# Folded query weights of the second attention made in the orientation in which they are used

## The diff under test

`fold_m` swaps the roles of its operands, so that M comes out transposed: 128 x 128 weights from `w_kc_q`, of which W_qr's 64 columns stream past. `fold_a` swaps them too: blocks of Wq of 128 x 128 are the weights and 64 columns of M' stream past, 16 matmuls instead of 4. Both transposes, their copies and the buffer `mT_sb` go. The second pair's A gets a buffer of its own, `a_alt`, where `aT_sb` stood. Six fold steps of a pair become three, and the counts of `f` and `fe` follow.

```diff
-        mT_sb = pl1.put("mT_sb", [P, K])
         m_sb = pl1.put("m_sb", [P, 2 * R])
...
         aT_sb = pa.put("aT_sb", [P, D])
+        a_alt = Plan(nc, pa.at - 4 * D, pa.at).put("a_alt", [P, KC, P])
+        a_w = (a_sb, a_alt)
...
             def fold_m(hg, u):
...
-                for c in range(QC):
-                    for j in range(2):
-                        mm = nc.tensor.matmul(PS[j * R:(j + 1) * R, fold_bank(u, 0, hg == g0), 0:K], wc_h[j][:, WC_R + c * R:WC_R + (c + 1) * R],
-                                              wc_h[j][:, WC_C + c * K:WC_C + (c + 1) * K], start=c == 0, stop=c == QC - 1)
+                for j in range(2):
+                    for c in range(QC):
+                        mm = nc.tensor.matmul(PS[:, fold_bank(u, 0, hg == g0), j * R:(j + 1) * R], wc_h[j][:, WC_C + c * K:WC_C + (c + 1) * K],
+                                              wc_h[j][:, WC_R + c * R:WC_R + (c + 1) * R], start=c == 0, stop=c == QC - 1)
                 mm.then_inc(sem(f"{p}_f"), 1)
-
-            def fold_mt(hg, u):
-                fold_done(hg, u, 1)
-                nc.tensor.transpose(PS[:, fold_bank(u, 1, hg == g0), 0:P], mT_sb[:, :], ident).then_inc(sem(f"{p}_f"), 1)
 
             def fold_a(hg, u):
...
                 for nh in range(2):
-                    for j in range(2):
-                        mm = nc.tensor.matmul(PS[j * R:(j + 1) * R, fold_bank(u, 2 + nh), :], m_sb[:, j * R:(j + 1) * R],
-                                              wq_h[j][:, nh * 512:(nh + 1) * 512], start=True, stop=True)
+                    for c in range(4):
+                        for j in range(2):
+                            cc, to = 4 * nh + c, c * P + j * R
+                            mm = nc.tensor.matmul(PS[:, fold_bank(u, 1 + nh), to:to + R], wq_h[j][:, cc * P:(cc + 1) * P],
+                                                  m_sb[:, j * R:(j + 1) * R], start=True, stop=True)
                     mm.then_inc(sem(f"{p}_f"), 1)
 
-            def fold_at(hg, u):
-                for nh in range(2):
-                    fold_done(hg, u, 3 + nh)
-                    for c in range(4):
-                        cc = 4 * nh + c
-                        mm = nc.tensor.transpose(PS[:, fold_bank(u, 4 + nh), c * P:(c + 1) * P], aT_sb[:, cc * P:(cc + 1) * P], ident)
-                    mm.then_inc(sem(f"{p}_f"), 1)
-
             def q_r1(hg, u, half, cs=range(KC)):
...
-                    mm = nc.tensor.matmul(PS[:, 6 + half, 0:HALF], a_sb[:, c, :],
+                    mm = nc.tensor.matmul(PS[:, 6 + half, 0:HALF], a_w[u][:, c, :],
...
                     else:
-                        pe.wait_ge(sem(f"{p}_fe"), 12 * (hg - g0) + 6)
+                        pe.wait_ge(sem(f"{p}_fe"), 6 * (hg - g0) + 3)
                         fold_m(hg, 1)
                         q_r1(hg, 0, 0)
-                        fold_mt(hg, 1)
+                        fold_a(hg, 1)
                         q_r1(hg, 0, 1)
-                        fold_a(hg, 1)
                         keys(hg, 0, 0)
-                        fold_at(hg, 1)
                         keys(hg, 0, 1)
...
                 values(hg, B - 2, 0)
-                if more and ly == 1:
-                    fold_mt(hg + 1, 0)
                 spread(B - 1)
...
                     fold_a(hg + 1, 0)
                 values(hg, B - 2, 1)
                 values(hg, B - 1, 0)
-                if more and ly == 1:
-                    fold_at(hg + 1, 0)
                 softmax_sum(hg, B - 1)
...
                         q_r1(g0, 0, 0, range(0, KC // 2))
-                        fold_mt(g0, 1)
+                        fold_a(g0, 1)
                         q_r1(g0, 0, 0, range(KC // 2, KC))
-                        fold_a(g0, 1)
...
-                dst, cols = ((mT_sb[:, :], K), (m_sb[:, :], P), (aT_sb[:, 0:512], 512), (aT_sb[:, 512:D], 512),
-                             (a_sb[:, 0:4, :].rearrange("p c r -> p (c r)"), 512),
-                             (a_sb[:, 4:KC, :].rearrange("p c r -> p (c r)"), 512))[n]
+                dst, cols = ((m_sb[:, :], P), (a_w[u][:, 0:4, :].rearrange("p c r -> p (c r)"), 512),
+                             (a_w[u][:, 4:KC, :].rearrange("p c r -> p (c r)"), 512))[n]
```

More of the change, by code:

```diff
@@ L650, in second_pair @@
             def second_pair(hg):
-                sp.wait_ge(sem(f"{p}_f"), 12 * (hg - g0) + 4)
+                sp.wait_ge(sem(f"{p}_f"), 6 * (hg - g0) + 3)
                 for a in range(2):
@@ L692, in body @@
                     for a in range(2, 2 if last else HA):
-                        sp.wait_ge(sem(f"{p}_f"), 12 * (hg - g0) + 10)
+                        sp.wait_ge(sem(f"{p}_f"), 6 * (hg - g0) + 6)
                         head_c(HA * hg + a + 2, a % 2)
@@ L770, in fold_bank @@
         def fold_bank(u, n, first=False):
-            if first and u == 1 and n < 2:
-                return 2 + n
-            return ((1, 0, 1, 0, 1, 0), (0, 1, 4, 5, 4, 5))[u][n]
+            if first and u == 1 and n == 0:
+                return 2
+            return ((1, 0, 1), (0, 4, 5))[u][n]
         def burst_after(k):
@@ L858, in fold_done @@
             def fold_done(hg, u, n):
-                pe.wait_ge(sem(f"{p}_fe"), 12 * (hg - g0) + 6 * u + n)
+                pe.wait_ge(sem(f"{p}_fe"), 6 * (hg - g0) + 3 * u + n)
             def fold_m(hg, u):
@@ L878, in fold_a @@
                     pe.wait_ge(sem(f"{p}_wq{j}"), 32 * hg + 16 * (u + 1))
-                fold_done(hg, u, 2)
+                fold_done(hg, u, 1)
                 if u == 1 and hg > g0:
@@ L898, in q_r1 @@
                 if half == 0 and cs[0] == 0:
-                    fold_done(hg, u, 6)
+                    fold_done(hg, u, 3)
                 if u:
@@ L981, in fold_all @@
                 fold_m(hg, u)
-                fold_mt(hg, u)
                 fold_a(hg, u)
-                fold_at(hg, u)
             def body(hg, first=False):
@@ L1146, in att_tensor @@
                 keys(g0, 0, 1, first=True)
-                pe.wait_ge(sem(f"{p}_fe"), 6)
+                pe.wait_ge(sem(f"{p}_fe"), 3)
             if "between" in parts:
@@ L1175, in fold @@
             def fold(hg, u, n):
-                dst, cols = ((mT_sb[:, :], K), (m_sb[:, :], P), (aT_sb[:, 0:512], 512), (aT_sb[:, 512:D], 512),
-                             (a_sb[:, 0:4, :].rearrange("p c r -> p (c r)"), 512),
-                             (a_sb[:, 4:KC, :].rearrange("p c r -> p (c r)"), 512))[n]
+                dst, cols = ((m_sb[:, :], P), (a_w[u][:, 0:4, :].rearrange("p c r -> p (c r)"), 512),
+                             (a_w[u][:, 4:KC, :].rearrange("p c r -> p (c r)"), 512))[n]
                 src = PS[:, fold_bank(u, n, hg == g0), 0:cols]
-                copy(dst, src, "f", 12 * (hg - g0) + 6 * u + n + 1, "fe")
+                copy(dst, src, "f", 6 * (hg - g0) + 3 * u + n + 1, "fe")
             def c_qr1(hg, u, half):
@@ L1220, in body @@
                         c_qr1(hg, 0, 1)
-                        for n in range(4, 6):
-                            fold(hg, 1, n)
                     else:
@@ L1225, in body @@
                         c_qr1(hg, 0, 0)
-                        fold(hg, 1, 1)
+                        for n in range(1, 3):
+                            fold(hg, 1, n)
                         c_qr1(hg, 0, 1)
-                        for n in range(2, 4):
-                            fold(hg, 1, n)
                         c_key(hg, 0, 0)
-                        for n in range(4, 6):
-                            fold(hg, 1, n)
                         c_key(hg, 0, 1)
@@ L1270, in body @@
                             absolute(hg, 3 * st + w)
-                    if st == B - 1 and more and ly == 1:
-                        for n in range(1, 4):
-                            fold(hg + 1, 0, n)
                     if late:
@@ L1295, in between @@
                     fold(g0, 1, 0)
-                    fold(g0, 1, 1)
                     lo, hi = LN_SETS["a1"][1]
@@ L1305, in att_scalar @@
                 eng.wait_ge(sem("m_fin"), 1)
-                for n in range(6):
+                for n in range(3):
                     fold(g0, 0, n)
@@ L2151, in ffn_sync @@
         def ffn_sync(sp):
-            sp.wait_ge(sem("a_f"), 12 * HG)
+            sp.wait_ge(sem("a_f"), 6 * HG)
             sp.wait_ge(sem("ab_done"), 24 * HG)
```

## The computation

```python
q_hk = (hidden_q @ Wq.T).reshape(b, s, H, K)          # H, K = 16, 128; hidden_q is layernorm(x)
q_big = jnp.einsum('bshk,hkq->bshq', q_hk, w_kc_q)    # q: 768
...
q_r = jnp.einsum('bshq,hqr->bhsr', q_big, W_qr)       # r: 64
k_r = jnp.einsum('bld,hdr->bhlr', kv_rope, W_kr)
scores = jnp.einsum('bhsr,bhlr->bhsl', q_r, k_r)
attn = jax.nn.softmax(scores, axis=-1)
ctx_c = jnp.einsum('bhsl,bld->bhsd', attn, kv_rope)
ctx_lat = jnp.einsum('bhsd,hkd->bshk', ctx_c, w_kc_kv)
out = ctx_lat.reshape(b, s, H * K) @ Wo.T
```

## Where the time went without the edit

| | |
|---|---|
| median of 3 runs | 3514.7 us (3514.16 to 3515.28) |
| span of the profiled execution | 3510.7 us |
| TensorE matmuls busy (PE) | 3428.3 us, 98% |
| TensorE weight loads (PEld) | 1797.5 us, 51% |
| VectorE (DVE), ScalarE (ACT), GpSimd (POOL) | 47%, 25%, 21% |
| mean granted TensorE clock | 0.993 of full speed |
| chain of work that ended last | PE 84%, DMA 7%, DVE 3%, ACT 1% |

### Profiler output for the unedited kernel

The page is one execution under the profiler, slowest core; times in us unless marked ns, Lnnn a source line. Parts: engine busy times, 40 slices in busy tenths (PEclk is TensorE's granted clock), DMA queues, the critical chain, the costliest instruction groups (busy, mean ns, idle before and its releaser), DMA issues.

```text
span 3510.7 us, 43050 instructions
## 1 busy us (share of the span) xinstructions
PE 3428.3 (98%) x16460; PEld 1797.5 (51%) x16461; DVE 1636.3 (47%) x1981; ACT 863.9 (25%) x1256; POOL 737.8 (21%) x706
## 2 busy tenths in 40 slices
PE   7999999999999889999999999999999999999999
PEld 4565565566456433333333346556565564554554
DVE  8763464565456441111111147446255365661651
ACT  2330131032023211111111125335153252220110
POOL 4200500410220012212222211000000002880860
PEclk9999999999999989999999999999999999999999
DMA  7631131132124196899888975446355251430420
GB/s 219 228 103 47 61 95 47 68 100 65 49 60 132 60 375 209 302 380 313 295 300 300 366 256 173 129 137 181 102 161 151 87 159 55 151 136 3 159 90 38
DMA packets 93172, 556.63 MB, mean 159 GB/s; under 512 B 11304, under 2 KB 11440, under 8 KB 74992
## 3 DMA queue, kind: packets, MB, share of 16 engines
q1 hardware_dynamic: 58432, 445.28, 35.7%
q0 software_dynamic: 31392, 93.76, 10.3%
q10 hardware_dynamic: 3216, 15.68, 1.6%
HBM read 517.62 MB, written 40.71 MB: 159 GB/s over the span
## 4 chain that ended last, share of the span: by engine, by line
PE 84%; DMA 7%; DVE 3%; ACT 1%; issue 1%; SPq 0%; POOL 0%; POOLq 0%; DVEq 0%; ACTq 0%
PE PS L968 15%; PE PS L2282 10%; PE PS L1951 10%; PE PS L1115 9%; PE PS L925 8%; PE PS L2308 5%; PE PS L1975 5%; PE PS L954 4%; DMA W<-in_W 4%; PE PS L819 4%; PE PS L836 3%; PE PS L903 2%; DMA acc_d<-ysb,sidxc 2%; PE PS L1051 2%; PE PS L851 2%; PE PS L978 1%
## 5 line engine op out<-in xcount | busy, mean ns | idle before, releaser
L968 PE MATMUL PS<-Sb,kvN 121*128 121x400 f32 (+1 forms) x1536 | 536.7, 499 | 0.0
L1951 PE MATMUL PS<-W,hT 128*64 128x512 f32 x2208 | 503.4, 598 | 11.7 <-DMA W<-in_W 8.8
L968 PEld LDWEIGHTS PS<-Sb,kvN 121*128 121x128 f32 (+1 forms) x1536 | 286.7, 190 | 205.9 <-issue 2.4
L2282 PE MATMUL PS<-xh,wq 128*128 128x400 f16 x2048 | 347.1, 332 | 1.8 <-DVE xh L1347 1.8
L2060 DVE TENSOR_TENSOR gu<-PS,bias 128x512 f32<-128x512 f32 x69 | 47.7, 692 | 628.9 <-PE PS L1951 601.5
L925 PE MATMUL PS<-kvT,wkr 128*128 128x363 f32 x1024 | 340.4, 475 | 0.0
L1115 PE MATMUL PS<-wb,ctxl 128*128 128x512 f32 x768 | 331.0, 592 | 0.0
L2238 POOL TENSOR_SCALAR gtq<-stg,thr 128x1024 f16<-128x1024 f32 x96 | 287.1, 3008 | 170.7 <-DMA stg<-in_F 142.9
L1523 POOL TENSOR_TENSOR qrope<-qrope,rt 128x400 f32<-128x400 f32 x156 | 157.7, 1035 | 719.1 <-DVE rt L1385 712.7
L1951 PEld LDWEIGHTS PS<-W,hT 128*64 128x64 f32 x2208 | 154.8, 137 | 299.1 <-issue 295.8
L2282 PEld LDWEIGHTS PS<-xh,wq 128*128 128x128 f16 x2048 | 200.2, 98 | 148.0 <-DVE xh L1347 2.3
(11 more groups left out here) (292 smaller groups left out, 3775.5 us busy)
## 6 DMA issues: line engine op xcount, KB each, us to landing
W<-in_W SPq DMA_DIRECT2D x98, 2048.0 KB, 12.4
stg<-in_F SPq DMA_DIRECT2D x32, 1536.0 KB, 6.4
kvT<-kvT_d SPq DMA_DIRECT2D x64, 726.0 KB, 4.3
kvN<-kvN_d SPq DMA_DIRECT2D x64, 726.0 KB
absin<-in_F POOLq DMA_DIRECT2D x48, 512.0 KB, 4.0
hn<-in_F POOLq DMA_DIRECT2D x48, 512.0 KB, 4.6
wb<-in_WB SPq DMA_DIRECT2D x8, 2560.0 KB, 9.7
wc_h<-in_WC SPq DMA_DIRECT2D x32, 576.0 KB, 6.3
```

Of the source, the lines that this page charges most:

```text
L968: mm = nc.tensor.matmul(PS[:, value_bank(b) + dc, 0:GW], kvN[b % 2][0:k, lc, dc * P:(dc + 1) * P], Sb[b % 2][0:k, lc, :], start=lc == 0, s ...
L1951: mm = nc.tensor.matmul(PS[g * BS:(g + 1) * BS, 2 + u % 2, :], hT2[k][:, c, half * BS:(half + 1) * BS], W2[:, q, o:o + N1], start=c == 0, ...
L2282: mm = nc.tensor.matmul(PS[:, 4 * q + 2 * w + half, 0:HALF], wq[q][:, w, c, :], xh[part][:, c, half * HALF:(half + 1) * HALF], start=c == ...
```

## A guess before measuring

TensorE was taken to bound the kernel: 12.6 us for seven folds, less 2.3 of waits, plus 0.7 for the first fold, gave +11 us, 3525.7. It predicted 3525 us, between 3516 and 3534, with chance 0.73 of slower.

## Timing with the edit

About level: a run takes 0.36% more time than it did.

The changed kernel takes 3527.86 us (median of 5 runs, 3525.72 to 3529.47) against 3514.7 us before (5 runs beside them): ratio 1.0036, 95% interval 1.0024 to 1.0048, or 13.2 us more. The profiled execution took 3528.53 us, its span is 3526.6 us. From the page after: the busy times and the chain that ended last.

What follows compares the result with a forecast made beforehand.

Steps and rivals of the forecast that it cites:

- TensorE bounds the stretch: Second attention: TensorE's timeline is an almost unbroken row of matmuls, so TensorE time per folded pair of heads counts.
- A record costs 0.11 us, load-bound: New folds M and A: each record takes 0.11 us, paced by its weight load; 56 records take 6.2 us.
- The rival of loads that overlap: New folds: overlapping loads, 0.055 us a record, 3.1 us a fold, kernel near 3503 us; chance of faster 0.10.
- that of loads and streams one after the other: New folds: load and stream in turn, about 0.14 us a record, kernel near 3537 us; no separate chance given.
- Each of the seven folds 1.8 us longer: Seven folds in the dense stretch: 6.2 us each after against 4.4 before, +12.6 us in all.
- a wait of 0.51 us for VectorE: Behind fold M in three groups: a longer fold covers this wait, giving back 0.51 us each.
- the own room: Before the second pair's queries: a separate buffer for its A removes the 0.74 us wait for a_sb.
- The first fold: Ahead of the layernorm, at half clock: overruns the 1.89 us of TensorE idle behind it, adding 0.7 us.
- The ScalarE copies that go: Copies on ScalarE removed by the change: they were off the path, so no time was counted for them.

## Review

### Why the time rose, and how the prediction stood

The main cause is the weight loads of the reversed folds. Every float32 record of the new folds loads 128 columns of weights to stream 64, and such loads follow each other at 0.111 us; 56 of them take 6.3 us where the old fold with its nine transposes took about 4.3. That the load and not the stream sets this pace is shown: with 128 columns streamed past the same weights (in all but four of the 56 records) fold A took the same 3.52 us and fold M 2.78 instead of 2.73. A fixed cost per record is no rival, as the old fold M's records of 64 weight columns followed each other at 0.061 us. With fold M of all eight folds made as before, each fold of a later second pair gave back 1.11 us, the first fold 4.5, and the kernel stood 5.9 us above the one before instead of 13.2. Seven folds in the dense stretch cost 9.2 of the 13.2 us. The Trainium skill, page "TensorE: Matmul & The Clock Gate", section "LDWEIGHTS (loading the stationary operand)", puts a load at about its columns divided by 1.2, in ns; for 128 columns that is an estimate of 107 ns. The 111 ns of this trace at full clock agree; at half clock such records followed each other at 0.21 us, and there the measurement decides.

The other 4.1 us are the first fold's. It starts at half clock, as before; but in the trace before, the clock rose ahead of the fold's end, and now it stayed at half through fold M, fold A and part of the keys behind them. So the way from its start to the keys grew from 8.90 to 12.76 us and the keys by another 2.4, and together they outgrew the 1.89 us of idle ahead of the layernorm. With this fold alone made as before, the idle came back (2.92 us), the way from the first fold to the second shrank from 24.09 to 19.24 us, and the kernel stood 9.6 us above the one before. That the new fold brings the 4 us is shown by this; why the clock rose so late is not. Part of it can be chance of the execution: the old fold's A step ran at half clock (3.45 us) in the trace of the kernel before and at full clock (1.87 us) in the run with this fold put back.

Point by point:

- TensorE bounds the stretch, and what counts is its time per fold: right. The landmarks between folds add up to 13.26 us, the measured difference.
- A record costs 0.11 us, load-bound, by four records of 84 columns in a routing stage: right, 0.110 to 0.114. The rival of loads that overlap (0.055 us a record, 3503 us) and that of loads and streams one after the other (0.14 us, 3537 us) both fell with this, the second also with the doubled stream.
- Each of the seven folds 1.8 us longer: the size came out at the three later second pairs, 1.74 to 1.76, as the sum of two parts: the fold's own records took 1.95 more (its eight transposes had delayed the next work by 0.87 us, not the 0.95 assumed), the queries and keys around them 0.2 less.
- At the three later first pairs a wait of 0.51 us for VectorE is covered, leaving 1.3: too much, it was 0.92. The stretch behind fold M shrank by 0.73 us, and that with the transpose of M, ahead of fold A, by another 0.33: the transpose went (0.11), and about 0.2 in which fold A had stood behind ScalarE's copy of the transposed M.
- In the first group the own room, a buffer for the second pair's A alone, takes away a wait of 0.74 us, leaving 1.06: the size came out, 1.19, but partly by luck. The old wait did go, but 0.50 us of the 1.19 are a wait that the prediction did not have: TensorE stood 0.83 instead of 0.33 us ahead of the layernorm's last transposes, behind ScalarE's copies of the second pair's A. With both pairs' A in one buffer, and those copies later, this wait was 0.33 us again while 1.57 us of waiting for A came up; on balance the room is worth 1.35 us in the new order.
- The first fold, put at 0.7 us beyond its cushion of 1.89 us of TensorE idle: this step missed, it cost 4.06. The prediction knew that the fold runs at half clock, but with 0.7 us it allowed some 2.6 us of growth; the fold grew by 3.86 us to the keys, and the keys, which it did not count, by 2.4, as the clock stayed at half into them.
- The ScalarE copies that go are off the path: not quite. The copy of the transposed M had held up fold A by about 0.2 us at each later first pair, and of the copies that stay, those of A in the first group now hold up the normalised x by 0.50 us.

The forecast of 3525 us came out 2.9 us low: 3.4 us too little for the first fold, 1.1 too much for three first pairs, and 0.7 lost where the sum of 3525.7 was rounded down. That it came this near owes something to errors that offset each other.

### What to carry to other kernels

When operands are swapped to save a transpose, count the weight columns that are loaded as well as those that stream: a float32 matmul that streams fewer columns than it loads is paid by the load, and a few transposes with narrower weights can be cheaper. Where a stretch begins at half clock, don't take over from the old trace when the clock will rise: here that moment differed even between two executions of the same fold. Ask what cushion is left if the clock stays low, and count the work behind that would then be slow too. A new wait or a wait gained is read at each place where the step occurs; here one fold cost 0.9, 1.2, 1.75 or 4.1 us, by what stood beside it.

### What was not expected of the hardware

TensorE worked without a gap of more than 0.6 us from 2054.6 us on, and yet the granted clock was 0.50 up to 2072 us while it loaded 128x128 weights and streamed 64 columns past each, and through the first keys. The run with one buffer for both pairs' A, whose first fold is the same, repeats it: half clock from that fold's start at 2053.3 us to about 2070.3. With the stream alone doubled to 128 columns the same loads saw the clock rise within fold M (0.64 in the mean of that stretch, 1.00 from fold A on), and with fold M in its old form it had risen by fold A, which then ran its 64-column records at full speed. In every later fold the changed kernel's records ran at full clock, entered from dense matmuls. So the streamed columns are a candidate: the first two differ in little else. But the wide form has one trace, and the moment of the rise also moved between two traces of the same old fold, so what lets the clock rise stays open. At half clock the records that the loads pace took twice as long, 7.06 us for 32 against 3.71, so a load here keeps TensorE's clock and not a fixed time.
